# Layer 1's attention product with V stationary in two column halves, a transposed output, and reciprocals spread over partitions by DMA

## The diff under test

V becomes the stationary operand (128 keys by 64 columns) and the exponentials `pT` stream 128 columns; the two heads of a pair write PSUM partitions 0 to 63 and 64 to 127, so the result is `oT` already. The o transposes and the transpose of the null weights go. The softmax sums become products with a stationary of 32 mask columns (`sums`), the null weights come by a product with the identity, both into a part of the first maxima bank. VectorE takes one reciprocal of 128x128, a DMA writes 16 rows of it to DRAM, two DMAs read them back onto 64 partitions each, and VectorE multiplies two 128x512 banks by them, one iteration later. The gate product stands ahead of the second scores; `weighted(b, 0)` stands behind `values`, `queries` and `up`; the residual add and the rounding of the hidden layer move from VectorE to GpSimd.

```diff
-            for hh in range(8 * half, 8 * half + 8):
...
-                mm = nc.tensor.matmul(op[c][:, k * VW:k * VW + HD + 1], pT[:, hh // 4, (hh % 4) * S:(hh % 4 + 1) * S], v[:, b % 2, hh, :],
-                                      start=True, stop=True)
+            for i in range(Q4):
+                for e in range(2):
+                    last = nc.tensor.matmul(op[half][e * HD:(e + 1) * HD, i * S:(i + 1) * S], v[:, b % 2, 8 * half + 4 * e + i, :],
+                                            pT[:, 2 * half + e, i * S:(i + 1) * S], start=True, stop=True)
+            last.then_inc(pv_done, 1)
+
+        def sums(b):
+            pe.wait_ge(exp_ready, 4 * b + 4)
+            pe.wait_ge(sel_ready, b + 1)
+            pe.wait_ge(pn_ready, b + 1)
+            pe.wait_ge(mxf_ready, 4 * b + 5 if b + 1 < B else 4 * b + 3)
+            for i in range(Q4):
+                for j in range(Q4):
+                    nc.tensor.matmul(denP[32 * j:32 * j + 32, :], mask_sel[:, b % 2, i, :], pT[:, j, i * S:(i + 1) * S],
+                                     start=(i == 0), stop=(i == Q4 - 1), skip_group_check=True)
+            for j in range(Q4):
+                last = nc.tensor.matmul(nullP[32 * j:32 * j + 32, :], pn[:, Q4 * j:Q4 * j + Q4, :].rearrange("p h g -> p (h g)"), ident[:],
+                                        start=True, stop=True, skip_group_check=True)
+            last.then_inc(sums_done, 1)
@@ tensor order, iteration b
-            if prior:
-                o_transposes(b - 1, 0)
+            if f is not None:
+                gate_part(f)
             if here:
                 scores(b, 1)
-            if prior:
-                o_transposes(b - 1, 1)
-            if f is not None:
-                gate_part(f)
             if more:
                 max_scores(b + 1, 0)
             if here:
-                weighted(b, 0)
                 values(b, 1)
...
             if here:
+                weighted(b, 0)
+                sums(b)
                 weighted(b, 1)
@@ vector
+        def inverse(b):
+            dve.wait_ge(sums_done, b + 1)
+            dve.wait_ge(nullT_ready, b + 1)
+            nc.vector.tensor_tensor(denT[:], denP, nullT[:], ALU.add).then_inc(inverse_seq, 1)
+            dve.wait_ge(inverse_seq, 2 * b + 1)
...
+            nc.vector.reciprocal(rT[:], denT[:]).then_inc(inverse_seq, 1)
+
+        def normalise(b, half):
+            dve.wait_ge(pv_done, 2 * b + half + 1)
+            dve.wait_ge(r_spread, 32 * (b + 1))
+            wait(dve, out_done, b)
+            nc.vector.tensor_tensor(oT[:, 4 * half:4 * half + 4, :].rearrange("p n q -> p (n q)"), op[half], r_all[:, half, :],
+                                    ALU.mult).then_inc(oT_ready, 1)
@@ sync
+        def spread(b):
+            sp.wait_ge(inverse_seq, 2 * b + 2)
...
+            sp.dma_start(r_rows, rT[0:P:G, :]).then_inc(r_stored, 16)
+            sp.wait_ge(r_stored, 16 * (b + 1))
...
+            for e in range(2):
+                rows = r_rows.rearrange("(a e i) q -> e a (i q)", a=2, e=2)[e]
+                sp.dma_start(r_all[e * HD:(e + 1) * HD, :, :], rows.partition_broadcast(HD)).then_inc(r_spread, 16)
@@ scalar: o_copy twice an iteration and the copy of wT go
+        def null_copy(b):
+            act.wait_ge(sums_done, b + 1)
+            wait(act, wT_ready, b)
+            nc.scalar.copy(nullT[:], nullP).then_inc(nullT_ready, 1)
@@ gpsimd
+        def residual(b):
+            slot_wait(g, y_in, b)
+            nc.gpsimd.tensor_tensor(x_res[:, b, :], x_res[:, b, :], y[:, b, :], ALU.add).then_inc(x2_ready, 1)
+        def hidden_round(f):
...
+            nc.gpsimd.tensor_scalar(hq[:], ht[:], -M, 127.0, ALU.add, ALU.min).then_inc(hq_ready, 1)
+        def null_weights(b):
...
+            nc.gpsimd.tensor_tensor(wT[:, b % 2, :], nullT[:], rT[:], ALU.mult).then_inc(wT_ready, 1)
@@ vector order, iteration b
+            if more:
+                sn_copy(b + 1)
             if 2 <= b < B + 2:
                 out_norm(b - 2)
...
-            if 2 <= b < B + 2:
-                quantise_x(b - 2)
             if f is not None:
                 gate_multiply(f)
-            if here:
-                normalise(b, 0)
-            if more:
-                sn_copy(b + 1)
+            if 1 <= b <= B:
+                normalise(b - 1, 0)
+                normalise(b - 1, 1)
...
             if f is not None:
                 multiply(f)
                 h_range(f)
+            if 2 <= b < B + 2:
+                quantise_x(b - 2)
             if here:
-                normalise(b, 1)
-            if f is not None:
-                h_round(f)
+                inverse(b)
             if more:
                 k_copy(b + 1, 1)
-            if here:
-                normalise(b, 2)
-                null_weights(b)
```

More of the change, by code:

```diff
@@ L1067, in attention_ffn_block @@
     Q4 = 4
-    VW = HD + 2
     SCALE = float(H) ** -0.5
-    CHUNKS = ((0, 6), (6, 11), (11, 16))
-    SN = slice(400, 400 + H)
-    WS = slice(420, 423)
+    G = P // H
+    SN = slice(D, D + H)
     M = 1.5 * 2.0 ** 23
@@ L1106, in attention_ffn_block @@
     qT, kT = sb("qT", [P, 2, NP, S]), sb("kT", [P, 2, NP, S])
-    v = sb("v", [P, 2, H, HD + 1])
+    v = sb("v", [P, 2, H, HD])
+    mask_sel = sb("mask_sel", [P, 2, Q4, Q4 * G])
     sn = sb("sn", [P, 2, H])
@@ L1110, in attention_ffn_block @@
     pT = sb("pT", [P, 4, Q4 * S])
[L1111 to L1115, removed]
+    dn, pn = sb("dn", [P, H]), sb("pn", [P, H, G])
+    nullT, denT, rT = sb("nullT", [P, S]), sb("denT", [P, S]), sb("rT", [P, S])
+    r_all = sb("r_all", [P, 2, Q4 * S])
+    oT, wT = sb("oT", [P, NP, S]), sb("wT", [P, 2, S])
     o = sb("o", [P, D])
@@ L1146, in attention_ffn_block @@
     t_done, exp_ready, dn_ready, pn_ready = sem("t_done"), sem("exp_ready"), sem("dn_ready"), sem("pn_ready")
-    pv_done, rd_done, oh_ready, wn_ready = sem("pv_done"), sem("rd_done"), sem("oh_ready"), sem("wn_ready")
-    ot_done, oT_ready, out_done, o_stats = sem("ot_done"), sem("oT_ready"), sem("out_done"), sem("o_stats")
+    pv_done, sums_done, nullT_ready, inverse_seq, wT_ready = (sem(n) for n in ("pv_done", "sums_done", "nullT_ready", "inverse_seq", "wT_ready"))
+    r_stored, r_spread = sem("r_stored"), sem("r_spread")
+    oT_ready, out_done, o_stats = sem("oT_ready"), sem("out_done"), sem("o_stats")
     rso_ready = sem("rso_ready")
@@ L1163, in attention_ffn_block @@
     tp = [psum[:, i, :] for i in (2, 3)]
-    op = [psum[:, i, :] for i in (4, 5, 4)]
+    op = [psum[:, i, :] for i in (4, 5)]
     pa, pb = psum[:, 6, :], psum[:, 7, :]
@@ L1167, in attention_ffn_block @@
     htp = pb.bitcast(BF16)[:, 0:F]
+    denP, nullP = maxp[0][:, 0:S], maxp[0][:, S:2 * S]
+    r_rows = nc.dram_tensor("a_r_rows", (H, S), F32, kind="Internal").ap()
     y, y_in, pos_g, gather_src = gathered["y"], gathered["sems"], gathered["pos_g"], gathered["src"]
@@ L1202, in store @@
             sp.dma_start(out[f], x4[:, f % 2, :]).then_inc(stored[f % 2], 16)
+        def spread(b):
+            sp.wait_ge(inverse_seq, 2 * b + 2)
+            if b >= 1:
+                sp.wait_ge(r_spread, 32 * b)
+            sp.dma_start(r_rows, rT[0:P:G, :]).then_inc(r_stored, 16)
+            sp.wait_ge(r_stored, 16 * (b + 1))
+            if b >= 1:
+                sp.wait_ge(oT_ready, 2 * b)
+            for e in range(2):
+                rows = r_rows.rearrange("(a e i) q -> e a (i q)", a=2, e=2)[e]
+                sp.dma_start(r_all[e * HD:(e + 1) * HD, :, :], rows.partition_broadcast(HD)).then_inc(r_spread, 16)
         context(0)
@@ L1208, in sync_part @@
         sp.dma_start(wf[:, 2, :].rearrange("p (c d) -> p c d", c=FC), wff["downT"].rearrange("(c p) d -> p c d", p=P)).then_inc(f_in, 16)
[L1209 to L1213, removed]
+        context(2)
+        context(3)
+        for b in range(B):
+            spread(b)
+            if b + 4 < B:
+                context(b + 4)
+            if b >= 4:
+                store(b - 4)
+        for f in range(B - 4, B):
             store(f)
@@ L1253, in mask_columns @@
         def mask_columns(b):
-            wait(g, pv_done, 3 * (b - 1))
-            nc.gpsimd.tensor_copy(v[:, b % 2, :, HD], mask_col[:, b:b + 1].broadcast_to([P, H])).then_inc(vm_ready, 1)
+            wait(g, sums_done, b - 1)
+            nc.gpsimd.tensor_copy(mask_sel[:, b % 2, :, :].rearrange("p i m -> p (i m)")[:, ::(Q4 + 1) * G],
+                                  mask_col[:, b:b + 1].broadcast_to([P, Q4])).then_inc(sel_ready, 1)
         def mask_context(b):
@@ L1274, in x_plus @@
         def x_plus(b):
-            g.wait_ge(x2_stats, 5 * b + 1)
+            g.wait_ge(x2_ready, b + 1)
             wait(g, x3_stats, 5 * (b - 1) + 3)
@@ L1292, in hidden_scales @@
             nc.gpsimd.tensor_scalar(cc[:, s], amc[:, s], amc[:, s], wk[:, 1:2], ALU.mult, ALU.mult).then_inc(sg_ready, 1)
+        def hidden_round(f):
+            g.wait_ge(ht_ready, f + 1)
+            wait(g, htr_done, f)
```

(149 more changed lines are left out.)

66 lines of the change are left out of this document (15 added, 51 removed).

## What the kernel has to compute

```python
xn = _ln(x, ln1_s, ln1_b)
cn = _ln(context, lnc_s, lnc_b)
q = xn @ Wq
kv = cn @ Wkv
k, v = jnp.split(kv, 2, axis=-1)
...
k = jnp.concatenate((nk, k), axis=2)
v = jnp.concatenate((nv, v), axis=2)
sim = jnp.einsum('bhid,bhjd->bhij', q * scale, k)
sim = jnp.where(mfull, sim, max_neg)
attn = jax.nn.softmax(sim, axis=-1)
out = jnp.einsum('bhij,bhjd->bhid', attn, v)
out = out.transpose(0, 2, 1, 3).reshape(b, n, h * d)
out = out @ Wo
return _ln(out, lno_s, lno_b)
```

## Baseline

| what | value |
|---|---|
| median of 3 runs | 1000.91 us (998.63 to 1001.92) |
| the profiled execution's own time | 1000.51 us |
| its span | 998.8 us |
| TensorE matmul (PE) busy | 902.3 us, 90% |
| TensorE weight load (PEld) busy | 742.0 us, 74% |
| VectorE (DVE) busy | 717.9 us, 72% |
| ScalarE (ACT) busy | 461.0 us, 46% |
| GpSimd (POOL) busy | 432.9 us, 43% |
| chain of waits that ended last: PE, DVE | 81%, 9% of the span |
| load of 258 KB (`e_w`), issue to landing | 2.8 us |
| store of 64 KB (`out`), issue to landing | 1.7 us |

### One profiled run, no edit

The page is one execution under the profiler, slowest core; times in us unless marked ns, Lnnn a source line. Parts: engine busy times, 40 slices in busy tenths (PEclk is TensorE's granted clock), DMA queues, the critical chain, the costliest instruction groups (busy, mean ns, idle before and its releaser), DMA issues.

```text
span 998.8 us, 26703 instructions
## 1 busy us (share of the span) xinstructions
PE 902.3 (90%) x9224; PEld 742.0 (74%) x9254; DVE 717.9 (72%) x2208; ACT 461.0 (46%) x1073; POOL 432.9 (43%) x1025
## 2 busy tenths in 40 slices
PE   2998899998699976999999999999999999999973
PEld 1766666665598865788888888888888888888851
DVE  2677788886525544678878888888788888887764
ACT  1554455554155542344454544544545445444442
POOL 5464588876522225253343443534434335343121
PEclk9999999999699997999999999999999999999995
DMA  8655400000656651000000000000000000000000
GB/s 215 217 209 195 156 15 21 13 13 13 199 149 163 164 134 30 7 7 14 11 18 10 9 18 10 11 16 9 18 9 10 17 11 17 10 12 4 4 7 8
DMA packets 47878, 54.20 MB, mean 54 GB/s; under 512 B 6658, under 2 KB 32642, under 8 KB 47746
## 3 DMA queue, kind: packets, MB, share of 16 engines
q1 hardware_dynamic: 33746, 28.43, 10.5%
q10 hardware_dynamic: 11952, 19.86, 5.4%
q0 software_dynamic: 2048, 4.20, 1.5%
HBM read 28.36 MB, written 24.12 MB: 53 GB/s over the span
## 4 chain that ended last, share of the span: by engine, by line
PE 81%; DVE 9%; issue 3%; ACT 2%; POOL 1%; DMA 1%; SPq 0%; ACTq 0%; POOLq 0%; DVEq 0%
PE psum L1529 11%; PE psum L1493 7%; PE psum L1441 6%; PE psum L1433 6%; PE psum L1474 6%; PE psum L1459 5%; PE psum L853 4%; PE psum L1498 3%; PE psum L843 3%; PE psum L354 3%; PE psum L1415 3%; PE psum L359 3%; PE psum L1483 2%; PE psum L371 2%; PE psum L378 1%
## 5 line engine op out<-in xcount | busy, mean ns | idle before, releaser
L1529 PE MATMUL psum<-a_v,a_pT 128*128 128x65 f32 x1024 | 124.4, 275 | 0.1
L1529 PEld LDWEIGHTS psum<-a_v,a_pT 128*128 128x128 f32 x1024 | 119.6, 192 | 1.5 <-issue 0.2
L459 ACT ACTIVATE l_pT<-psum 128x512 f32<-128x512 f32 x128 | 72.9, 598 | 40.1 <-PE psum L359 35.1
L1298 POOL TENSOR_TENSOR f_hd<-f_hmc,f_wmean 128x1 f32<-128x1 f32 x32 | 6.1, 191 | 196.4 <-DVE f_hr L1872 196.4
L573 DVE TENSOR_REDUCE l_mx<-psum 128x4 bf16<-128x512 f32 x128 | 81.8, 680 | 1.5 <-PE psum L345 1.4
L1756 DVE TENSOR_REDUCE a_mxf<-psum 128x4 f32<-128x512 f32 x128 | 81.1, 675 | 0.0
L1441 PEld LDWEIGHTS psum<-a_cTm,a_Wk 128*128 128x128 f32 x512 | 62.6, 193 | 22.4 <-issue 22.4
L1645 ACT ACTIVATE a_pT<-psum 128x512 f32<-128x512 f32 x128 | 69.5, 599 | 20.3 <-PE psum L1498 20.3
L1433 PEld LDWEIGHTS psum<-a_xT,a_Wq 128*128 128x128 f32 x512 | 66.2, 196 | 16.3 <-issue 14.8
L1493 PE MATMUL psum<-a_qT,a_kT 64*128 64x128 f32 x1024 | 74.4, 285 | 0.0
L1441 PE MATMUL psum<-a_cTm,a_Wk 128*128 128x128 f32 x512 | 71.8, 284 | 0.4 <-ACT a_qT L1660 0.4
(11 more groups left out here) (289 smaller groups left out, 2243.8 us busy)
## 6 DMA issues: line engine op xcount, KB each, us to landing
sorted_x<-r_zeros ACTq DMA_DIRECT2D x12, 1408.0 KB, 5.8
e_w<-in_E_W1b SPq DMA_DIRECT2D x39, 258.0 KB, 2.8
e_xt<-sorted_x SPq DMA_DIRECT2D x39, 64.0 KB, 2.4
sorted_y<-e_yt ACTq DMA_DIRECT2D x39, 64.0 KB, 2.7
a_cin<-in_ctx SPq DMA_DIRECT2D x32, 64.0 KB, 1.9
out<-f_x SPq DMA_DIRECT2D x32, 64.0 KB, 1.7
x_res<-in_x SPq DMA_DIRECT2D x1, 512.0 KB, 5.7
l_cT<-in_ctxT SPq DMA_DIRECT2D x1, 512.0 KB, 7.0
```

The lines of the kernel that those rows point to most:

```text
L459: nc.scalar.activation(pT[:, k, :], tp[k], ACT.Exp, scale=SCALE).then_inc(exp_ready, 1)
L1529: mm = nc.tensor.matmul(op[c][:, k * VW:k * VW + HD + 1], pT[:, hh // 4, (hh % 4) * S:(hh % 4 + 1) * S], v[:, b % 2, hh, :], start=True, s ...
```

## A guess before measuring

The prediction took TensorE to bound the kernel where the change acts: 1001 us before, minus 56 us on TensorE, plus 10 us for stalls and the bare DMA round trip, about 955 us; 938 to 985 in 8 cases of 10.

## Timing with the edit

Change in run time: -3.9%.

The kernel takes 961.15 us (median of 4 runs, 959.31 to 963.53) against 1000.19 us before (4 runs): 39 us less, a ratio of 0.9611 with a 95% interval of 0.9583 to 0.9638. The profiled execution spans 958.7 us (before 998.8 us).

What follows compares the result with a forecast made beforehand.

Steps and rivals of the forecast that it cites:

- TensorE bounds layer 1: Where the change acts, 600 to 800 us, TensorE is busy 198.4 of 200 us; its savings should show nearly whole.
- half-width products overlap, and twofold: Product with V: two 64-column halves run at once, 70 ns a record, 32 records a block, 2.25 us.
- The sum of TensorE's terms, -56 us: TensorE: -4.0 - 1.2 - 0.3 + 2.25 + 1.1 + 0.3, about -1.8 us a block, -56 us for 32 blocks.
- the old product's 44.1 us by 11 blocks: TensorE, 600 to 800 us: the old product with V takes 44.1 us for eleven blocks, 4.0 us each.
- The rival, that halves don't overlap, with 1027 us: Product with V: 64-column halves don't overlap as 32-column groups do; about 1027 us; slower by over 0.3% given 0.07.
- The price of 4.5 us a block: Product with V on TensorE if halves do not overlap: 4.5 us a block instead of 2.25.
- The 5 us allowed for stalls: VectorE stays behind TensorE, but its order carries more waits: 5 us in all.
- VectorE's work, forecast at 13.7 us a block: VectorE after its losses and gains: about 13.7 us of work in an iteration of 16.5 us.
- The drain, 5 us: End of the last block: the DMA round trip, hidden between iterations elsewhere, lies bare and adds 5 us.
- the 2.8 us assumed: DMA round trip of the reciprocals: 2.8 us taken from the page for loads of 256 KB.

## Looking back

### Why the prediction was right, and where it was off

The main cause of the 39 us is TensorE's time. The prediction read that TensorE bounds layer 1 and that the new products hold it for a shorter time, and that is what happened: blocks follow each other every 16.65 us instead of 18.07 us, with TensorE at 99% busy both times. With three quarters of the new softmax sums left out the kernel took 940.9 us, 20.2 us less, where those products had held TensorE for 21 us. So its time still shows nearly one for one.

**That half-width products overlap, and twofold,** was forecast from layer 0's products in 32-column groups. It holds: 32 records keep TensorE busy for 2.19 us, where 2.25 us were forecast. With the halves run one after the other instead of alternating, the kernel took 990.7 us, 29.5 us more: most of the gain. By the starts 32 records of half width hold TensorE 2.05 us, and 32 of full width with the same 128 streamed columns (0.119 us each from start to start, as the products of the keys) would by this estimate hold it 3.8 us, a factor of 1.86. Alternating alone brings 3.02 us down to 2.05 us, a factor of 1.47.

**The sum of TensorE's terms, -56 us, was the term that was mis-sized**; it came out near -44 us. (Its own terms, -1.85 us a block over 32 blocks, would even make -59 us.) It took busy times. In these traces a matmul's record runs on after the next has begun (274 ns long for the old product with V, whose records begin 0.11 us apart), so each group's busy time holds an overlap with its neighbour. Five groups went and four came, and those that went overlapped more: 0.72 us a block against 0.39 us. Another 0.13 us came from dividing the old product's 44.1 us by 11 blocks, though its 364 records are those of 11.4 blocks. From first start to next first start it is 4.64 us out and 3.28 us in, -1.36 us; -1.42 us was measured. The null weights' transpose shows it at its clearest: 0.27 us busy, 0.11 us held.

**The rival, that halves don't overlap, with 1027 us**, was priced too high: with the halves one after the other the kernel took 990.7 us. The price of 4.5 us a block was that of full-width products by busy time. By the starts these would take 3.8 us, and half-width products on one half at a time take 3.02 us. So this mechanism would not have turned the sign.

**The 5 us allowed for stalls did not come**: TensorE's idle time is 0.15 us a block after as before, and VectorE's work, forecast at 13.7 us a block, came to 13.8 us. But the forecast missed the largest risk. The product's result is now divided one iteration later, so the bank is free later, and the order of the engines had to move with it. With the new products in the old order (gate behind the second scores, first half of the product ahead of the second values, quantising ahead of the gate multiply) the kernel took 1072.6 us, 7% slower than before: TensorE waits 2.06 us a block for VectorE's multiply, and then, in 29 of 30 blocks, runs at half clock (granted 0.50) for about 3.4 us. The one block that kept full clock took 18.8 us instead of 20.4 us, so the wait costs 2.1 us a block and the clock 1.6 us. Moving only the product back took 980.8 us, moving only gate and quantising back 979.2 us. The new order is thus what keeps the gain. Whether it would gain anything with the old products was not tried; the products taken out and put in leave only 0.06 of the 1.42 us a block for all else.

**The drain, 5 us**, was a little less, and only in part for the reason forecast, the bare DMA round trip. From the last copy of an output block to the end takes 24.6 us after and 22.3 us before, and the start another 1 us. VectorE waits 1.7 us there for the spread of the reciprocals, though each of the two loads took 4.1 us instead of the 2.8 us assumed. The rounding that moved to GpSimd stands on the chain of waits with 1.95 us in each of the first two of the last blocks, where VectorE took 0.44 us:

```profile
932.30 1.95 POOL f_hq L1319
934.30 0.62 PE psum L1583 x4
...
941.84 1.94 POOL f_hq L1319
```

What either costs by itself was not tried. -44 us and some 3 us at the ends make the 40 us between the two profiled spans.

**That the forecast of 955 us lay only 6 us off is in part luck.** With the term at -44 us it would have been about 967 us; the 5 us allowed for stalls that did not come, and nearly 2 us too much for start and drain, made good about half of the error of 12 us.

### What to carry to other kernels

Cost TensorE's work by the distance from a group's first start to the next group's, never by its busy time, and take into account what it will stand beside. When a result is consumed an iteration later, list which banks it holds and move their next writer behind the new reader in every engine's order; here two moves that cost 18 to 20 us each cost 111 us together, since the pause grew from 0.4 to 2.06 us and half the clock followed it.

### What the runs showed of the hardware

- Pauses of 0.32 to 0.39 us once a block leave the granted clock at 1.00. A pause of about 2.06 us once a block, every 20.4 us, is followed in 29 of 30 blocks by some 3.4 us at a granted clock of 0.50, and it then returns to 1.00; one block kept 1.00.
- An f32 transpose of 128x128 holds TensorE 0.11 us among full-width transposes, and 0.26 us between products on 32- or 64-column groups.
- Rounding 128x512 f32 to bf16 takes GpSimd 1946 ns and VectorE 427 ns, a factor of 4.6, while the residual add of 128x128 f32 takes 465 ns there and 530 ns on VectorE (another f32 add of that size takes VectorE 292 ns; why this one takes longer was not tried).
- Two loads of 256 KB, each read from 4 KB of DRAM and spread over 64 partitions, land after a median of 4.1 us, where a plain load of 258 KB lands after 2.8 us. Beside them the 64 KB loads of the context go from 1.9 to 3.8 us, and from 600 to 800 us no engine waits for them.
